# A two-layer graph kernel on 8 cores: h turned in 32 by 32 blocks by VectorE and sixteen transfers from the third batch on

## What was changed

From batch 2 on h is normalised at the end of step c = 3 of batch n - 2. VectorE then transposes each 32 by 32 block of it within its 32 partitions into a new tile, h_blocks; SyncE moves the blocks by sixteen transfers, one for each pair of a source group and a target group of 32 partitions, back into the memory of h, seen as h_turned. ScalarE and VectorE make hT from h_turned instead of from the score banks, at the same place of their programs, after the last q and k of the batch before. turn_h is left for batch 1 alone (batch 0 has its own code).

```diff
--- before.py
+++ after.py
@@ -105,6 +105,10 @@
         xr = sb("xr", [P, RING, NT, D])
         adjn = xr[:, RING - 1, 0, :].rearrange("p (t m) -> p t m", t=NT)
         h = sb("h", [P, NT, D])
+
+        QUAD = 32
+        h_blocks = sb("h_blocks", [P, DC, NT, P])
+        h_turned = h[:, :, :].rearrange("p t d -> p (t d)").rearrange("p (k n) -> p k n", n=N)
         hT = split_pair("hT", [P, DC, N])
 
         K_HI, K_LO, Q_HI, Q_LO = range(4)
@@ -197,6 +201,9 @@
         stats2, mv2_ready, rs2_ready, z_ready, xb_ready = (sem(n) for n in ("stats2", "mv2_ready", "rs2_ready", "z_ready", "xb_ready"))
         h_first_ready, nm1_ready, nm2_ready = sem("h_first_ready"), sem("nm1_ready"), sem("nm2_ready")
         h2_hi_done, h2_ready = sem("h2_hi_done"), sem("h2_ready")
+        h_blocks_ready, h_turned_ready = sem("h_blocks_ready"), sem("h_turned_ready")
+        FIRST_BY_BLOCKS = 2
+        QUADS = P // QUAD
 
         def f32(ap):
             return ap.bitcast(F32)
@@ -282,6 +289,15 @@
                 sp.wait_ge(drained["w1"], b * NT + NT)
                 sp.dma_start(out[b].rearrange("(t p) d -> p t d", p=P), xr[:, b % RING, :, :]).then_inc(x_stored[b % RING], 16)
 
+            def turn_blocks(n):
+
+                sp.wait_ge(h_blocks_ready, (n - FIRST_BY_BLOCKS + 1) * NT)
+                for a in range(QUADS):
+                    for q in range(QUADS):
+                        source = h_blocks[a * QUAD:(a + 1) * QUAD, :, :, q * QUAD:(q + 1) * QUAD].rearrange("p k t j -> p (k t) j")
+                        to = h_turned[q * QUAD:(q + 1) * QUAD, :, :].rearrange("p k (t m) -> p (k t) m", t=NT)[:, :, a * QUAD:(a + 1) * QUAD]
+                        sp.dma_start(to, source).then_inc(h_turned_ready, 16)
+
             load_w_after("wo", "wq")
             load_w_after("w1", "wk")
             load_x(3)
@@ -292,6 +308,8 @@
                     sp.wait_ge(mask_ready, 1)
                     sp.wait_ge(filled["adj"], 2)
                     load_x(RING - 1)
+                if c == 3 and i + 2 < NB:
+                    turn_blocks(i + 2)
                 if c == 0 and i >= 3:
                     store_out(i - 3)
                 if c == 0 and i >= 3 and i - 3 + RING < NB:
@@ -427,7 +445,12 @@
 
             def hi_of(kind, n, part):
                 acc = banks_of(kind, n)[part]
-                act.wait_ge(filled[kind], filled_count(kind, n, part))
+                if kind == "ht" and n >= FIRST_BY_BLOCKS:
+                    act.wait_ge(h_turned_ready, (n - FIRST_BY_BLOCKS + 1) * QUADS * QUADS * 16)
+
+                    act.wait_ge(filled["qk"], count_of(n * PAIRS - 1, 1))
+                else:
+                    act.wait_ge(filled[kind], filled_count(kind, n, part))
                 if kind == "qk":
                     c, ring = n % PAIRS, n % 2
                     if n >= 2:
@@ -442,6 +465,8 @@
                     act.activation(v[:, n % 2, part, :, 0, :], acc[:, :].rearrange("p (h d) -> p h d", h=H), ACT.Copy).then_inc(hi_done[kind], 1)
                 elif kind == "ht" and n == 0:
                     act.activation(flat(hT[0][:, chunks_of(part), :]), acc[:, :], ACT.Relu).then_inc(hi_done[kind], 1)
+                elif kind == "ht" and n >= FIRST_BY_BLOCKS:
+                    act.activation(hT[0][:, chunks_of(part), :], h_turned[:, chunks_of(part), :], ACT.Relu).then_inc(hi_done[kind], 1)
                 elif kind == "ht":
                     act.activation(tokens_from(hT_of(n)[0], part), turned(acc[:, :]), ACT.Relu).then_inc(hi_done[kind], 1)
                 elif kind == "adj":
@@ -618,6 +643,8 @@
                        f32(v[:, n % 2, part, :, 0, :]), drained[kind])
                 elif kind == "ht" and n == 0:
                     lo(flat(hT[1][:, chunks_of(part), :]), acc[:, :], flat(f32(hT[0][:, chunks_of(part), :])), drained[kind], op0=ALU.max)
+                elif kind == "ht" and n >= FIRST_BY_BLOCKS:
+                    lo(hT[1][:, chunks_of(part), :], h_turned[:, chunks_of(part), :], f32(hT[0][:, chunks_of(part), :]), drained[kind], op0=ALU.max)
                 elif kind == "ht":
                     lo(tokens_from(hT_of(n)[1], part), turned(acc[:, :]), f32(tokens_from(hT_of(n)[0], part)), drained[kind], op0=ALU.max)
                 elif kind == "adj":
@@ -737,8 +764,15 @@
                     drain_both("y", NB - 3)
                 if g + 2 <= LAST:
                     drain_both("qk", g + 2)
-                if c == 0 and 1 <= i and i + 1 < NB:
-                    normalise(h, xr[:, (i + 1) % RING, :, :], mv1, rs1, rs1_ready, h_ready, i + 1)
+                if c == 3 and i + 2 < NB:
+                    n = i + 2
+                    normalise(h, xr[:, n % RING, :, :], mv1, rs1, rs1_ready, h_ready, n)
+                    if n > FIRST_BY_BLOCKS:
+
+                        dve.wait_ge(h_turned_ready, (n - FIRST_BY_BLOCKS) * QUADS * QUADS * 16)
+                    for t in range(NT):
+                        dve.wait_ge(h_ready, n * NT + t + 1)
+                        dve.transpose(h_blocks[:, :, t, :], h[:, t, :].rearrange("p (k m) -> p k m", k=DC)).then_inc(h_blocks_ready, 1)
                 if g == LAST:
                     normalise(z, xr[:, (i - 1) % RING, :, :], mv2, rs2, rs2_ready, z_ready, i - 1)
 
@@ -945,9 +979,9 @@
                 pe.wait_ge(drained["qk"], count_of(g, 1))
                 if g >= 1:
                     pe.wait_ge(logit_ready, g * 2 * NT)
-                if g % PAIRS == 2 and g // PAIRS + 1 < NB:
-
-                    pe.wait_ge(drained["ht"], count_of(g // PAIRS + 1, 1))
+                if g == 2:
+
+                    pe.wait_ge(drained["ht"], count_of(1, 1))
                 if g == 3:
 
                     pe.wait_ge(drained["adj"], count_of(0, 1))
@@ -1058,9 +1092,8 @@
                 if g == 2:
                     turn_adj()
                 qk_phase(g + 2, 1, ALL_K[1:])
-                if c == 1 and i + 1 < NB:
-
-                    turn_h(i + 1)
+                if g == 1:
+                    turn_h(1)
                 product_phase(g, 1)
 
             n = NB - 1
```

## The program it belongs to

```python
# x (64, 256, 512) f32, adj (256, 256)
h = maximum(layernorm(x), 0.0)
q = h @ Wq + bq; k = h @ Wk + bk; v = h @ Wv + bv      # 8 heads of 64
scores = q . k / 8 + (1 - adj) * -1e9
x = x + (softmax(scores) . v) @ Wo + bo
h = maximum(layernorm(x), 0.0)
x = x + (adj . h) @ W1 + b1
```

## Where the time went without the edit

| | |
|---|---|
| time, median of 3 runs | 345.65 us (345.48 to 346.03) |
| profiled execution: its time / its span | 343.92 / 342.1 us |
| spans of the 8 cores | 341.0 to 342.1 us |
| granted TensorE clock | 0.999 to 1.000 |
| busy: TensorE matmul / weight load | 334.9 us (98%) / 315.4 us (92%) |
| busy: VectorE / ScalarE / GpSimd | 240.8 (70%) / 222.0 (65%) / 181.9 us (53%) |
| chain that ended last | TensorE 84%, VectorE 3%, SyncE queue 3%, DMA 3% |
| SyncE's and the hardware queues: packets, MB, share of 16 engines | 10,744, 13.90, 13.1% |
| transfers after the weights are in | x 512 KB, 3.7 us to landing; out 512 KB, 2.8 us |

### One profiled run, no edit

One profiled execution on the slowest core, in us unless ns is written; L12 is line 12 of the kernel. 1 busy time (PEld: TensorE's weight loads), 2 busy tenths in 40 slices (PEclk: granted clock), 3 DMA queues, 4 the chain that ended last, 5 costly groups with the idle time before them and its releaser, 6 DMA issues.

```text
span 342.1 us, 11028 instructions; the slowest of 8 cores (341.0 to 342.1 us)
## 1 busy us (share of the span) xinstructions
PE 334.9 (98%) x4575; PEld 315.4 (92%) x4575; DVE 240.8 (70%) x693; ACT 222.0 (65%) x582; POOL 181.9 (53%) x216
## 2 busy tenths in 40 slices
PE   8979999999999999999999999999999999999996
PEld 8979999999889899999999999999999999999885
DVE  3697868788679665886469757586667764668663
ACT  3777877677877476674766667575766756774440
POOL 2283756666497427373284732665254642875441
DMA  7958400000001030001100021000100001000103
GB/s 173 259 162 259 137 4 2 2 2 4 2 2 33 2 125 2 2 3 60 66 0 5 2 80 46 2 2 3 64 2 2 2 9 57 3 2 2 61 2 123
DMA packets 10953, 15.12 MB, mean 44 GB/s; under 512 B 652, under 2 KB 5272, under 8 KB 10904
## 3 DMA queue, kind: packets, MB, share of 16 engines
q1 hardware_dynamic: 10744, 13.90, 13.1%
q0 software_dynamic: 160, 0.52, 0.5%
HBM read 10.23 MB, written 4.19 MB: 42 GB/s over the span
## 4 chain that ended last, share of the span: by engine, by line
PE 84%; DVE 3%; SPq 3%; DMA 3%; POOL 2%; ACT 2%; issue 2%; POOLq 0%; DVEq 0%
PE dense L872 35%; PE dense L816 23%; PE probT L977 9%; PE score L958 7%; PE probT L940 4%; DMA xr<-x 3%; SPq L252 2%; PE dense L1107 2%; PE score L1107 1%; PE score L924 1%; PE dense L1124 1%; POOL prob L380 1%; PE dense L887 0%; PE score L872 0%; SPq L262 0%
## 5 line engine op out<-in xcount | busy, mean ns | idle before, releaser
L380 POOL TENSOR_TENSOR prob<-prob,rtotal 128x512 f32<-128x512 f32 x64 | 65.8, 1042 | 67.7 <-DVE rtotal L638 67.7
L521 ACT ACTIVATE prob<-logit,low 128x256 f32<-128x256 f32 x128 | 64.3, 504 | 26.4 <-DVE low L690 24.7
L816 PE MATMUL dense<-hT_hi,wq_hi 64*128 64x256 f32 x208 | 58.1, 279 | 0.1
L816 PE MATMUL dense<-hT_hi,wk_hi 64*128 64x256 f32 x208 | 58.1, 279 | 0.0
L816 PE MATMUL dense<-hT_hi,wk_lo 64*128 64x256 f32 x208 | 57.8, 278 | 0.0
L816 PE MATMUL dense<-hT_hi,wq_lo 64*128 64x256 f32 x208 | 57.8, 278 | 0.0
L816 PE MATMUL dense<-hT_lo,wq_hi 64*128 64x256 f32 x208 | 57.8, 278 | 0.0
L816 PE MATMUL dense<-hT_lo,wk_hi 64*128 64x256 f32 x208 | 57.7, 277 | 0.0
L343 POOL TENSOR_TENSOR oT_lo<-omain,oT_hi 128x256 fp32r<-128x256 f32 x32 | 23.7, 739 | 59.9 <-ACT oT_hi L469 59.9
L656 DVE SCALAR_TENSOR_TENSOR omain<-probT,bias_cols,orest 64x256 f32<-64x256 f32 x64 | 30.6, 478 | 35.3 <-ACT orest L465 34.2
L690 DVE CUSTOM_DVE_ANT_0 logit<-score,mask 128x256 f32<-128x256 f32 x128 | 48.7, 418 | 6.2 <-PE score L958 6.2
(11 more groups left out here) (198 smaller groups left out, 1112.3 us busy)
## 6 DMA issues: line engine op xcount, KB each, us to landing
xr<-x SPq DMA_DIRECT2D x7, 512.0 KB, 3.7
out<-xr SPq DMA_DIRECT2D x7, 512.0 KB, 2.8
stage<-L_gnn_Wq SPq DMA_DIRECT2D x4, 256.0 KB, 6.0
stage<-L_gnn_Wk SPq DMA_DIRECT2D x4, 256.0 KB, 6.4
xr<-L_gnn_Wv SPq DMA_DIRECT2D x2, 512.0 KB, 7.5
stage<-L_gnn_Wo SPq DMA_DIRECT2D x4, 256.0 KB, 4.8
stage<-L_gnn_weight SPq DMA_DIRECT2D x4, 256.0 KB, 7.2
xr<-x SPq DMA_DIRECT2D x2, 256.0 KB, 3.6
```

The lines of the kernel that those rows point to most:

```text
L380: pool.tensor_tensor(prob[:, e, :, :], prob[:, e, :, :], rtotal[:, e * NT:(e + 1) * NT].unsqueeze(2).to_broadcast((P, NT, N)), ALU.mult).t ...
L521: act.activation(prob[:, e, t, :], logit[:, e, t, :], ACT.Exp, bias=low[:, k:k + 1], scale=-1.0, accum_out=total[:, k:k + 1]).then_inc(exp ...
L816: mm = pe.matmul(accs[part][:, 0:N], (wq, wk)[part][s][own, k, cols(c)], hT_of(n // PAIRS)[m][own, k, :], start=(phase == 0 and k == 0 and ...
```

## A guess before measuring

TensorE was taken to bound the stretch; six turnings left out, 6 x 0.46 = 2.8 us (allowed 2.5 to 3.3), with added VectorE work and transfers free, gave 342.8 us, range 341.9 to 346.5.

## On the chip

The edit cost 0.61% of the run time.

The changed kernel took 347.48 us (median of 9 runs, 345.90 to 348.42) against 345.35 us (343.73 to 346.03) for the kernel before on the same chip: ratio 1.0061, interval 1.0042 to 1.0080. It is slower by 2.1 us, where 342.8 us was forecast.

The account below looks back on a forecast made before the run.

Parts of the forecast that it names:

- a turning left out: On TensorE, between a batch's rows and its next matmul: 0.46 us saved per batch, 6 x 0.46 = 2.8 us.
- 1.2 us of room: VectorE, batch's last step: pT_lo ends at 243.6 instead of 242.8, attention product starts at 244.78, so added work costs nothing.
- Making hT from the new place costs nothing: ScalarE and VectorE making hT from h_turned: not stated in the prediction, which gave it no cost in its sum.
- The transfers take 13 to 14 us and are in time: Sixteen transfers on SyncE's queue from 240.3 end near 254; hT is due about 258.3, some 4 us left.
- the 45 ns of the loading at the start: Cost per packet read at kernel start (5,315 packets, 83.4% of 16 engines, 18 us); gave 11.6 us before issue and landing.
- The strongest way to the other side: Transfers take 20 us, ScalarE waits 2 us past the slack per batch, TensorE stops: about 352 us; slower overall 0.20.

## Afterwards

### Why the prediction was wrong

The change made the kernel 2.1 us slower (ratio 1.0061, 1.0042 to 1.0080), where 2.8 us less was forecast. The main cause is the place of VectorE's new work in the short steps of the first batches: normalising and two block transposes, 2.2 us together, at the end of steps 3 and 7 (the last steps of the first two batches) lengthened steps 4 and 8 by 1.37 us each. A run that added only this work for batches 2 and 3 to the kernel before, with no transfer, was 2.6 us slower (ratio 1.0075, 1.0048 to 1.0103), with the same two steps at 9.35 and 9.33 us.

- *TensorE bounds the kernel, and a turning left out gives 0.46 us, or a little more, in each of six batches.* Right where it was read: from batch 4 on the steps with a turning went from 11.20 to 10.66 us. With the blocks from batch 4 on alone the kernel took 342.70 us, 0.75% less than before. Wrong as a product with six. In batch 2 the step with the turning got 0.94 us shorter and the step behind it 1.68 us longer; in batch 3 TensorE met GpSimd's scaling of the probabilities, which already ended last there, and its step grew by 0.49 us.
- *VectorE's work at the end of a batch's last step leaves 1.2 us of room, so it costs nothing.* This is the step that failed. The room was read at the end of batch 5 and taken for all six. There it was right: in the changed kernel the last pT_lo (the lo half of the turned probabilities) ended 1.05 us ahead of the attention product that needs it, against 1.2 forecast, and the next step grew by only 0.06 us. In steps 3 to 8 TensorE has only half of a v or wo product to do, steps 3, 4, 7 and 8 last 7.9 us instead of 10.65, and VectorE was idle for only 0.65 us ahead of its v drain. The page's row of 40 slices, which averages over steps, hid this; the timeline of one early batch would have shown it. The transposes were sized nearly right: 0.66 to 0.70 us each, against 0.5 to 0.6.
- *Making hT from the new place costs nothing.* This wasn't stated; the sum held it as a term of nothing, and it failed too. The lo half now has both operands in SBUF and took 2.44 us for a pair in batch 2 instead of 1.29, beside GpSimd's addition of a bias; step 6 grew by 1.68 us. With that addition moved one step later the pair took 1.29 us again, step 6 was 8.64 instead of 9.77 us, and the time fell to 0.28% above before. The trace agrees with the rule of the Trainium skill, SBUF — State Buffer, Who interferes with whom, that a VectorE instruction with two SBUF inputs contends with a GpSimd instruction that reads SBUF. Read beside the diff, it names this cost ahead of any run, though not its size.
- *The transfers take 13 to 14 us and are in time.* About right in its total and wrong in its parts, so in part by luck. Sixteen were issued in 10.9 to 12.9 us, and a transfer landed 2 us after its issue; a packet took 13 ns of an engine, not the 45 ns of the loading at the start, so issuing sets the pace and not the packets. ScalarE's wait before it made hT ended with a matmul in every batch, never with a transfer.
- *The strongest way to the other side was late transfers.* It did not happen; the kernel became slower by a way that the forecast had judged to be free. Its price was also added up wrongly: 2 us in each of six batches on top of 342.8 us make 354.8 us, where about 352 was given.

### What to carry to other kernels

Where steps of a kernel differ in length, room for moved work has to be read in the shortest step that gets it, not in a late, regular one. An operand that moves from PSUM to SBUF can give a VectorE instruction two SBUF operands; look then at what GpSimd reads at that moment and at what waits behind either. A change that pays 0.54 us a batch in the long steps and costs 1.4 us in the short ones is best made in the long ones alone: here that turned +0.6% into -0.75%.

### What the runs showed of the hardware

- VectorE's transposition of 128 x 512 f32 in 32 by 32 blocks took 0.66 to 0.70 us, the time of a two-operand instruction of that size (0.69 us).
- Both sides pay when two SBUF operands of VectorE meet a reader on GpSimd: one hT_lo took up to 1.78 us instead of 0.69, and GpSimd's pair 3.00 instead of 2.53 us.
- Transfers from SBUF to SBUF in packets of 128 bytes cost 13 ns of an engine a packet. The issue of one, 256 packets, took SyncE's queue 0.59 to 2.14 us, median 0.61 (core 6); over sixteen that is 0.68 to 0.81 us each. The Trainium skill, DMA: Bandwidth & Descriptors, Why small descriptors are slow, says that transfers within SBUF are spared the penalty of small packets; the 13 ns do not speak against that, but no run here moved such packets from or to HBM, so it was not tested.
- Single cores have a mean granted clock of 0.994 or 0.995 over the span: 19 of 72 in the nine runs of the changed kernel, 22 of 136 in 17 runs of the one before. A stretch at the lower clock level of 1.2 GHz makes it, on core 3 after early in the kernel, about 1 us after TensorE had waited 2.5 us for the first v drain (time, busy times of five engines, granted clock, DMA share, GB/s):

```profile
24.00:28.00 4.00, 1.72 (x24) 1.73 (x26) 4.00 (x13) 2.42 (x5) 2.38 (x5) 0.91 0.58 123
28.00:32.00 4.00, 4.00 (x50) 4.00 (x50) 1.12 (x7) 1.79 (x8) 2.03 (x2) 0.66 0.72 242
```

The mean clock of 0.91 and 0.66 makes 0.36 + 1.36 = 1.7 us lost. It explains why the slowest core of a run often lies 2 us above the median core. It does not make the difference between the kernels: the cores at full clock alone had a median span of 343.5 us in these nine runs and 341.5 us in those 17.
